# A graph kernel whose gather passes visit one tile at a time in batches of four

**Trace summary.** How to read it: one execution, slowest core, us unless ns; L and a number is a source line. 1 busy time by engine, 2 the same in 40 slices (tenths; PEclk the granted TensorE clock), 3 DMA queues, 4 the chain that set the end, 5 groups by cost and what they waited for, 6 DMA issues and landing times.

```text
span 5704.7 us, 102124 instructions
## 1 busy us (share of the span) xinstructions
PE 4276.7 (75%) x22444; PEld 3294.4 (58%) x22445; DVE 3864.6 (68%) x12325; ACT 2202.1 (39%) x7087; POOL 2774.4 (49%) x2704
## 2 busy tenths in 40 slices
PE   6555559987777777596888888875788888885688
PEld 3321118845555555484666666664666666664687
DVE  8979991235555555446777777774577777777698
ACT  8703550031111111034454545442455545553554
POOL 0000000027777777302777777760577777774343
PEclk9979999975555555597999999997899999998899
DMA  1001237621121111344777777760577777774233
GB/s 57 1 9 66 102 137 293 265 112 52 52 52 52 52 52 52 132 180 133 201 202 201 202 199 201 200 188 33 162 203 202 202 200 202 201 201 121 87 131 106
DMA packets 253089, 784.21 MB, mean 137 GB/s; under 512 B 59353, under 2 KB 99205, under 8 KB 240207
## 3 DMA queue, kind: packets, MB, share of 16 engines
q0 software_dynamic: 168960, 533.63, 34.2%
q1 hardware_dynamic: 84047, 249.50, 11.8%
HBM read 712.56 MB, written 70.38 MB: 137 GB/s over the span
## 4 chain that ended last, share of the span: by engine, by line
POOL 32%; issue 31%; PE 16%; DVE 13%; ACT 4%; DMA 3%; DVEq 1%; POOLq 0%; ACTq 0%; SPq 0%
POOL arena L603 32%; PE banks L931 7%; PE banks L1115 2%; DVE arena L1322 2%; PE banks L908 2%; DVE arena L1150 1%; DVE arena L1535 1%; DVE arena L1319 1%; DVE arena L1538 1%; DVE x_cur L1367 1%; ACT arena L652 1%; ACT arena L657 1%; PE banks L1009 1%; PE banks L847 1%; PE banks L1102 1%
## 5 line engine op out<-in xcount | busy, mean ns | idle before, releaser
L603 POOL DMA_INDIRECT arena<-att_table,index_now x1760 | 1763.8, 1002 | 630.8 <-issue 598.9
L603 POOL DMA_INDIRECT arena<-rel_table,index_now x880 | 838.9, 953 | 1498.5 <-DVEq L1565 1230.6
L1074 PE MATMUL banks<-arena 128*128 128x260 f32 x3520 | 1113.6, 398 | 445.4 <-DVE arena L1619 445.4
L759 ACT ACTIVATE arena<-arena 128x64 f32<-128x64 f32 x3520 | 888.5, 335 | 1044.2 <-DVE arena L1614 1044.2
L1075 PE MATMUL banks<-arena 128*128 128x260 f32 x3520 | 1067.4, 385 | 0.0
L1074 PEld LDWEIGHTS banks<-arena 128*128 128x128 f32 x3520 | 638.8, 191 | 626.6 <-DVE arena L1619 407.4
L1619 DVE TENSOR_TENSOR arena<-arena 128x512 f32<-128x512 f32 x1320 | 836.2, 688 | 15.0
L780 ACT ACTIVATE onehot_t<-banks 128x512 bf16<-128x512 f32 x666 | 397.8, 597 | 1121.2 <-PE banks L1039 994.4
L1077 PE MATMUL banks<-arena 128*128 128x128 f32 x1760 | 644.2, 477 | 228.1 <-DMA arena<-rel_table,index_now 225.7
L1075 PEld LDWEIGHTS banks<-arena 128*128 128x128 f32 x3520 | 674.8, 192 | 105.6
L1077 PEld LDWEIGHTS banks<-arena 128*128 128x128 f32 x1760 | 446.6, 318 | 406.9 <-DMA arena<-rel_table,index_now 405.5
(11 more groups left out here) (262 smaller groups left out, 5397.3 us busy)
## 6 DMA issues: line engine op xcount, KB each, us to landing
arena<-c_matrix SPq DMA_DIRECT2D x36, 3200.0 KB, 10.6
arena<-c_matrix SPq DMA_DIRECT2D x28, 1600.0 KB, 6.9
c_matrix<-arena SPq DMA_DIRECT2D x200, 200.0 KB, 1.9
arena<-att_table,index_now POOLq DMA_INDIRECT x1760, 3.8
arena<-rel_table,index_now POOLq DMA_INDIRECT x880, 2.5
rel_table<-arena SPq DMA_DIRECT2D x26, 512.0 KB, 2.6
att_table<-arena SPq DMA_DIRECT2D x52, 256.0 KB, 2.0
arena<-target_rows SPq DMA_DIRECT2D x50, 64.0 KB, 2.9
```

The costliest lines, as they stand in the source:

```text
L603: pool.indirect_dma_start(rows_g[:, s, b, 0:cols], None, table, bass.IndirectOffsetOnAxis(ap=index_now[:, k, b:b + 1], axis=0)).then_inc(s ...
L759: last = act.activation(rows_w[:, s, b, h * HID:(h + 1) * HID], rows_g[:, s, b, h * HID:(h + 1) * HID], ACT.Copy, scale=rows_w[:, s, b, HC ...
L1074: pe.matmul(ps_sum[:, s, 0:HALF], hot, rows_w[:, s, b, 0:HALF], **flags)
```

**Old kernel.**

| what | value |
|---|---|
| median of three runs | 5726.18 us |
| the profiled execution's own time | 5706.5 us |
| its span, first to last instruction | 5704.7 us |
| TensorE busy | 4276.7 us (75%) |
| VectorE busy | 3864.6 us (68%) |
| GpSimd busy | 2774.4 us (49%) |
| ScalarE busy | 2202.1 us (39%) |
| mean granted TensorE clock | 0.864 of full speed |
| chain that ended last, by engine | POOL 32%, issue 31%, PE 16%, DVE 13%, ACT 4%, DMA 3% |
| gathers (L603) | 1760 in the attention passes, 880 in the relational pass |

**Task.**

```python
# relational layer: one row of a table of 8 * 3125 rows per edge
norm = 1.0 / deg[edge_type * n + dst]                       # deg: edges of that type into that target, at least 1
out = segment_sum(hw[edge_type * n + src] * norm[:, None], dst)
...
# attention layer (twice with 8 heads x 64, once with one head x 128)
e = leaky_relu(al_src[src] + al_dst[dst], 0.2)
ex = exp(e - segment_max(e, dst)[dst])
out = segment_sum(h[src] * (ex / segment_sum(ex, dst)[dst])[:, :, None], dst)
```

**Change tried.** A visit is now one tile of 128 edges to one window. The number of visits is 782 tiles and 24 for tiles that two windows share, rounded up to 808, and they are worked on in 202 batches of four. The index columns of all visits lie in SBUF as columns that the gathers name directly, the gathers are written out one by one, and there are 12 row slots, three batches. The one-hot that the look-up needs is no longer turned on TensorE: the target rows are stored to memory at the start, SyncE broadcasts a batch of them to all partitions, and VectorE compares. In the attention passes one VectorE operation weighs four rows. The sums of a window stay in PSUM until its last visit, in one of two pairs of banks; ScalarE takes them out and clears the banks. TensorE finds the windows of a batch in one packed word. The lists of visits are built at the start from a different, longer selection. The core of the diff follows; removed functions are in the listing above.

```diff
-B = 4
-GROUP = B * P
-GROUPS = -(-E // GROUP)
-V = GROUPS + WINDOWS - 1
 UNROLL = 4
 LONG_TURN = 12
-AHEAD = 3
 TILES = -(-E // P)
+BATCH = 4
+V = -(-(TILES + WINDOWS - 1) // BATCH) * BATCH
+NB = V // BATCH
+T_CHUNKS = -(-TILES // P)
+VL = T_CHUNKS * P
+ROW_SLOTS = 3 * BATCH
+AT_ONCE = 4
...
+        def loop_turns(eng, body, tail):
+            for b in range(4):
+                body(b, b % 2, b % 3, b // 3)
+            with eng.Fori(0, (NB - 4) // 6) as i:
+                for k in range(6):
+                    body(i * 6 + 4 + k, k % 2, (k + 4) % 3, i * 2 + (k + 4) // 3)
+            tail(NB, NB % 2, NB % 3, NB // 3)
+        def windows_of(eng, b):
+            packed = eng.value_load(step_pack[0:1, b:b + 1] if isinstance(b, int) else step_pack[0:1, bass.ds(b, 1)],
+                                    min_val=0, max_val=2 ** (PASS_BITS + 2 * BATCH - 1) - 1)
+            found = [packed & (2 ** PASS_BITS - 1)]
+            for k in range(2 * BATCH - 1):
+                found.append(found[-1] + ((packed >> (PASS_BITS + k)) & 1))
+            return [nc.s_assert_within(eng.snap(w), 0, WINDOWS - 1, skip_runtime_bounds_check_because="the packed list holds windows only")
+                    for w in found]
...
+                    def load_targets(b, s, r, turn):
+                        if later(b, 3):
+                            sp.wait_ge(sem("onehot_turned"), turned + b - 2)
+                        sp.dma_start(targets_f[:, r, :], visit_rows.rearrange("(b v) e -> b (v e)", v=BATCH)[bass.ds(b, 1), :]
+                                     .rearrange("b e -> (b e)").partition_broadcast(P)).then_inc(sem(f"targets_loaded{r}"), 16)
+                    loop_turns(sp, load_targets, lambda *_: None)
...
-                def gather(n, k):
-                    s = k % 2
-                    if later(n, 2):
+                summed, weighted = before(phase, "sum_ready"), before(phase, "weighted")
+                for n in range(V):
+                    if n >= ROW_SLOTS:
                         if what == "att8":
-                            pool.wait_ge(sem("half_weighted"), half + n - 1)
+                            pool.wait_ge(sem("weighted"), weighted + n - ROW_SLOTS + 1)
                         else:
-                            pool.wait_ge(sem("sum_ready"), summed + n - 1)
-                    pool.wait_ge(sem("index_staged"), staged + n + 1)
-                    pool.sem_inc(sem("gather_turn"), 1)
-                    for b in range(B):
-                        if b == B // 2 and what == "att8" and later(n, 2):
-
-                            pool.wait_ge(sem("rows_used"), used + n - 1)
-                            pool.sem_inc(sem("gather_turn"), 1)
-                        pool.indirect_dma_start(rows_g[:, s, b, 0:cols], None, table,
-                                                bass.IndirectOffsetOnAxis(ap=index_now[:, k, b:b + 1], axis=0)
-                                                ).then_inc(sem(f"gathered{s * B + b}"), 16)
-
-                loop_visits(pool, lambda: None, gather, lambda: None, steps=LONG_TURN)
+                            pool.wait_ge(sem("sum_ready"), summed + n - ROW_SLOTS + 1)
+                    pool.indirect_dma_start(rows_g[:, n % ROW_SLOTS, 0:cols], None, table,
+                                            bass.IndirectOffsetOnAxis(ap=index[:, n:n + 1], axis=0)
+                                            ).then_inc(sem(f"gathered{n % ROW_SLOTS}"), 16)
...
+                    summed, taken_out = before(phase, "sum_ready"), before(phase, "window_out")
+                    cols, halves = (D, 1) if what == "norm" else (HALF, 2)
+                    some = x_cur[:, 0:4, :].rearrange("p w c -> p (w c)")[:, 0:cols]
+                    act.wait_ge(sem("pass_begun"), 1 + sum(k == "pass" for k, _ in PHASES[:phase]))
+                    for k in range(4):
+                        last = act.activation(banks[:, k, 0:cols], some, ACT.Copy, scale=0.0)
+                    last.then_inc(sem("sums_free"), 2)
+                    def evict(w, s):
+                        end = act.value_load(window_end[0:1, w:w + 1] if isinstance(w, int) else window_end[0:1, bass.ds(w, 1)], min_val=1, max_val=V)
+                        act.wait_ge(sem("sum_ready"), end + summed if summed else end)
+                        for x in range(halves):
+                            into = wide[:, bass.ds(w, 1), x * HALF:(x + 1) * HALF] if what == "att8" else acc[:, bass.ds(w, 1), 0:D]
+                            act.activation(into, banks[:, 2 * s + x:2 * s + x + 1, 0:cols], ACT.Copy).then_inc(sem("window_out"), 1)
+                        act.wait_ge(sem("window_out"), (w + 1) * halves + taken_out)
+                        for x in range(halves):
+                            last = act.activation(banks[:, 2 * s + x, 0:cols], some, ACT.Copy, scale=0.0)
+                        last.then_inc(sem("sums_free"), 1)
+                    with act.Fori(0, WINDOWS // 2) as i:
+                        for s in range(2):
+                            evict(i * 2 + s, s)
+                    evict(WINDOWS - 1, (WINDOWS - 1) % 2)
...
+                    flat_banks = banks[:, :, :].rearrange("p k c -> p (k c)")
+                    def look_up(b, s, found):
+                        if later(b, 2):
+                            pe.wait_ge(sem("joined"), at["joined"] + b - 1)
+                        pe.wait_ge(sem("onehot_turned"), at["onehot_turned"] + b + 1)
+                        for k in range(BATCH):
+                            last = pe.matmul(banks[:, 4 + s, k * n_values:(k + 1) * n_values], onehot_t[:, s, k * P:(k + 1) * P],
+                                             values[:, bass.ds(found[k], 1), 0:n_values], start=True, stop=True)
                         last.then_inc(sem("looked_up"), 1)
...
+                    def sum_rows(b, s, r, turn, found):
+                        cols, halves = (D, 1) if what == "norm" else (HALF, 2)
+                        bank_of = [nc.s_assert_within(pe.snap((w & 1) << 10), 0, 1024, skip_runtime_bounds_check_because="one bit") for w in found]
+                        for k in range(BATCH):
+                            if k % 2 == 0:
+                                pe.wait_ge(sem("sums_free"), found[k + 1] + (at["sums_free"] + 1))
+                                pe.sem_inc(sem("sum_begun"), 1)
+                            if what == "norm" and k == 0:
+                                for q in range(BATCH):
+                                    pe.wait_ge(sem(f"gathered{r * BATCH + q}"), at[f"gathered{r * BATCH + q}"] + turn * 16 + 16)
+                            pe.wait_ge(sem("weighted"), at["weighted"] + b * BATCH + k + 1)
+                            for x in range(halves):
+                                row = rows_g[:, r * BATCH + k, 0:D] if what == "norm" else rows_w[:, s, k, x * HALF:(x + 1) * HALF]
+                                last = pe.matmul(flat_banks[:, bass.ds(bank_of[k] + 512 * x, cols)], onehot[:, s, k, :], row,
+                                                 start=False, stop=True, skip_group_check=True)
+                            last.then_inc(sem("sum_ready"), 1)
+                    def visit(b, s, r, turn):
+                        found = windows_of(pe, b)
+                        if later(b, 1):
+                            look_up(b, s, found[BATCH:])
+                            sum_rows(b - 1, 1 - s, (r - 1) % 3, turn - (r == 0), found[:BATCH])
+                        else:
+                            look_up(b, s, found[:BATCH])
+                    def last_sums(b, s, r, turn):
+                        found = windows_of(pe, b)
+                        sum_rows(b - 1, 1 - s, (r - 1) % 3, turn - (r == 0), found[:BATCH])
+                    loop_turns(pe, visit, last_sums)
...
+            half_v = VL // 2
+            pe.wait_ge(sem("lists_taken"), 1)
+            pe.wait_ge(sem("stops_ready"), 1)
+            for half in range(2):
+                for c in range(T_CHUNKS):
+                    pe.matmul(ps_t[:, half, 0:half_v], ones_16[:, :], tile_reached[:, c, half * half_v:(half + 1) * half_v], start=(c == 0), stop=(c == T_CHUNKS - 1))
+            for c in range(T_CHUNKS):
+                last = pe.matmul(ps_v[:, 0, 0:WINDOWS], ones_16[:, :], window_passed[:, c, 0:WINDOWS], start=(c == 0), stop=(c == T_CHUNKS - 1))
+            last.then_inc(sem("stops_summed"), 1)
+            pe.wait_ge(sem("picks_ready"), 1)
+            for k, into in ((0, ps_sum), (1, ps_t), (2, ps_v)):
+                for half in range(2):
+                    for c in range(T_CHUNKS):
+                        last = pe.matmul(into[:, half, 0:half_v], p_list[:, c, k, :], select[:, c, half * half_v:(half + 1) * half_v],
+                                         start=(c == 0), stop=(c == T_CHUNKS - 1))
+            last.then_inc(sem("visits_ordered"), 1)
+            pe.wait_ge(sem("visit_rows_made"), 1)
+            for c in range(T_CHUNKS):
```

(120 more changed lines are left out.)

399 lines of the change are left out of this document (131 added, 268 removed).

**After the run.** New time over old: 1.0433, so slower.

The kernel became slower: 5972.19 us (median of four runs, 5966.49 to 5979.19) against 5725.63 us of the kernel before on the same chip, a ratio of 1.0433 with a 95% interval of 1.0415 to 1.0451. The profiled execution after the change took 5979.19 us, its span is 5977.3 us; the span before was 5704.7 us. These two spans lie 272.6 us apart, the medians 246.6 us.

The account below looks back on a forecast made before the run. The prediction took GpSimd's gathers to bound the three gather passes, with VectorE and TensorE under 5.2 us a batch. Sum: 5726 - 90 (relational pass) - 270 (attention passes) + 35 (list building) = 5400 us, range 5300 to 5490.

Parts of the forecast that it names:

- the price of a gather in an attention pass: Attention passes: a gather costs about 1.30 us, entered in the sum as 1.295 us for each of 808 gathers.
- 1046 us were predicted: Each attention pass: from 220 x 5.37 = 1181 us to 808 x 1.295 = 1046 us, minus 135 us.
- the four-row product: VectorE in the attention passes: about 2.2 us per batch of four, where three separate products take 1.9 us.
- GpSimd sets the gather passes: All three gather passes: GpSimd's gathers set the time, at least 1.25 us for each gather.
- the 0.30 us between gathers: GpSimd, between one gather and the next: 0.30 us is the price of issuing, and constant index columns keep it.
- 808 gathers replace 880: Each gather pass: 782 tiles and 24 shared borders, rounded to 808 gathers, instead of 220 x 4 = 880.
- the relational pass falls from 1100 to 1014 us: Relational pass: 880 x 1.25 = 1100 us becomes 808 x 1.255 = 1014 us, minus 90 us.
- a batch on TensorE, at 3.8 us: TensorE per batch of four: 8 matmuls of 0.39 us and the look-ups, about 3.8 us, under 5.2 us.
- VectorE's sum: VectorE per batch: 2.2 us of product and some 2.1 us of one-hots and small steps, 4.3 us, under 5.2 us.
- The list building: Start of the kernel: longer list building, 42 matmuls at 0.67 us and wider VectorE steps, plus 35 us.
- The named way to a slower kernel: Attention passes: TensorE clock falls to 0.51, matmuls double, a batch takes 6.7 us, kernel about 6010 us; chance of slower 0.07.
- The rival that the new broadcasts of target rows slow the gathers: Experiments' rival: target-row broadcasts, 128 KB a batch, slow the gathers; doubling them costs some 300 us per attention pass; no chance given.

**Why the prediction was wrong.**

The main cause: the four-row product reads two inputs from SBUF, and a gather that starts during it is held until it ends. In the attention passes this raised the mean gather from 1.00 to 1.34 us, in passes that GpSimd sets. With the product split into four operations of one row and nothing else changed, the kernel took 5513.86 us instead of 5972.19 us. With four rows in one operation but the factors read from PSUM, a product of the same 2.29 us held no gather (0.945 us in the mean for those that start inside it, 2.48 us in the changed kernel), and the kernel took 5517.13 us. The kernel before took 5713.54 us among those runs, so without the stall the rest of the change is worth some 200 us.

- The step that failed is the price of a gather in an attention pass, "about 1.30 us", carried over from the kernel before. It is 1.64 us, and 808 x 1.64 = 1325 us stand where 1046 us were predicted; in two passes that is 558 of the 572 us between the 5400 us predicted and the 5972.19 us measured. The prediction priced the four-row product well, 2.2 us against 2.295 us measured, but only as VectorE's own time, and dropped it because a batch on VectorE stayed under 5.2 us. What the product does to a gather was put at nothing, without a reason.
- The hint was in the trace of before: gathers there took up to 1.47 us instead of 0.95 us, and of the 340 in the attention passes that took over 1 us, 336 had started inside a one-row product, 0.69 us long. One of them, between 4404 and 4407 us:

```profile
4404.46 1.90 DVE L1619 TENSOR_TENSOR arena<-arena 128x512 f32<-128x512 f32 x3
4405.45 1.12 POOL L603 DMA_INDIRECT arena<-att_table,index_now  x1 [0.30 <-issue]
```

- The four-row product, more than three times as long, makes a gather up to 2.1 us longer than the 0.95 us of one that is not held.
- That GpSimd sets the gather passes was right of the changed kernel's attention passes: 486 gathers of 1.347 us and the 0.30 us behind each fill 800 us. Of the kernel before it was right only in part: with two of its one-row products done as one operation the gathers took 61.6 us more, and the kernel took only 11 us more.
- That the 0.30 us between gathers is a price of issuing, which constant index columns keep, was borne out: with 12 slots, constant columns and nothing to wait for it is 0.30 us still.
- That 808 gathers replace 880 and that the relational pass falls from 1100 to 1014 us had the right sign and nearly the size: 1107 us to 1035 us.
- That a batch on TensorE, at 3.8 us, stays under 5.2 us was wrong too, though the stall hid it. The prediction counted eight matmuls of 0.39 us, but 0.39 us is the mean of one record of the trace and each of these matmuls leaves two, 16 to a batch. With the gathers freed a batch takes 5.41 us, and TensorE works or waits for issue through nearly all of it: 3.77 us of sums, 1.17 us of look-ups that follow each other 0.33 us apart, and the gaps between them. So without the stall the kernel ended near 5515 us, not at 5400 us: two passes of 202 batches, 0.23 us more each than 1046 us allow, are 94 us of that. VectorE's sum was sound, 4.3 us predicted and 3.9 us busy a batch in the changed kernel; its 1.9 us for three one-row products is their busy time in a visit (836.2 us in 440 visits), not three times 688 ns, which is 2.06 us.
- The list building was priced at 35 us and cost 28 us.
- The named way to a slower kernel, the attention passes at a clock of 0.51 with matmuls of twice the time, did not come about: the clock there is 0.86. It was 0.98 with the product split, where TensorE had less to wait for. The 7% that the prediction gave to a slower kernel rested on this way, so it holds nothing of what happened.
- The rival that the new broadcasts of target rows slow the gathers is out: doing each of them twice cost 16 to 28 us in all.

**What to carry to other kernels.**

Price an operation also by what it keeps others from doing: when GpSimd's gathers set a pass, fewer and longer VectorE operations with two SBUF inputs can cost more than they save, because a gather that starts during one is held to its end. Look in the trace for the few long instances behind an unchanged median, and at which operation they end behind. Put one of the two inputs in PSUM, or keep the operations short, and then look again for what bounds the pass next.

**What the hardware showed that was not expected.**

The hold is sharp. In the attention passes of the changed kernel 421 gathers start inside a product. The 402 that start 0.04 us or more into it all end 0.81 to 0.83 us after the product does, whether they started 0.05 us into it (3.06 us long) or 1.29 us (1.89 us). The 19 that start within its first 0.04 us took 0.95 us, like those that started before the product. With one of the product's inputs in PSUM the hold is gone at equal length.

The Trainium skill, page "SBUF — State Buffer", section "Who interferes with whom", says that a VectorE instruction with two SBUF inputs contends with a GpSimd instruction that reads SBUF, because its second input comes through a read interface that the two engines share, and that the contention is an exclusive lock. The traces here agree, with 2.48 us for the gathers inside a product and 0.945 us once it had a single SBUF input; that what is held is the gather's read of its index column was not tried apart. The same section of the Trainium skill tells of a probe in which this kind of operation did not stall a transfer. The gathers here, with their index column in SBUF, were stalled, so that finding does not carry over to them.

A stall in a pass that GpSimd sets and the same stall in one with slack cost very different amounts. In the changed kernel the gathers of the attention passes took 635 us more than 0.946 us each, and the two ways to be rid of most of that took some 450 us off the time. In the kernel before, a two-row product added 61.6 us to the gathers and 11 us to the time.
